# Loading each expert's weights in two transfers, up part and down part, with separate waits

## The edit

Each expert's load is split in two transfers, columns 0 to 2047 (up part) and 2048 to 3071 (down part). From expert 11 on, the up part is loaded after the up-products of the tile that used the buffer (`up_psum`), and the down part after its down-products (`y_psum`). The semaphores are now one for each of 6 tiles in rotation and each part, in place of one for each buffer. Up-products wait for up parts alone, and down-products for down parts.

```diff
--- before.py
+++ after.py
@@ -37,7 +37,8 @@
 DUP_TABLE, DUP_EARLY = 2, 5
 NGD = 6
 V_FROM = 4
-NWB = 11
+NWB, NWT = 11, 6
+UPW, WROW = 2048, 3072
 TOK = 512
 CAP = 64
 NOV = 8
@@ -258,6 +259,14 @@
                 return [(2 * i + h, slice(CAP * h, CAP * h + CAP)) for h in range(2)]
             return [(E3 + 4 * (i - E3 // 2) + q, slice(OVER * q, OVER * q + OVER)) for q in range(4)]
 
+        def taken_over(i):
+
+            return [e for e in range(NWB, E3 + NOV) if tile_of(e - NWB) == i]
+
+        def loaded(i):
+
+            return 16 * sum(len(parts(j)) for j in range(i % NWT, i + 1, NWT))
+
         small = {}
         used = [0]
 
@@ -343,9 +352,15 @@
             sp.wait_ge(S("x_ready"), NT * 0 + NT)
             for l in range(3):
                 sp.dma_start(L1W[:, l], a[f"L1_W{l}"].rearrange(chunks, p=P)).then_inc(S(f"L1W{l}_loaded"), 16)
+            def load_up(e, rows_):
+                sp.dma_start(wbuf[e % NWB][:, 0:UPW], rows_[:, 0:UPW]).then_inc(S(f"up_w{tile_of(e) % NWT}"), 16)
+
+            def load_down(e, rows_):
+                sp.dma_start(wbuf[e % NWB][:, UPW:WROW], rows_[:, UPW:WROW]).then_inc(S(f"down_w{tile_of(e) % NWT}"), 16)
+
             def load_expert(e):
-                j = e % NWB
-                sp.dma_start(wbuf[j], a["L3_w"][e]).then_inc(S(f"expert_w{j}"), 16)
+                load_up(e, a["L3_w"][e])
+                load_down(e, a["L3_w"][e])
 
             for e in range(5):
                 load_expert(e)
@@ -366,14 +381,20 @@
             sp.wait_ge(S("xe_psum"), 1)
             sp.wait_ge(S("tokens_stored"), 16 * (NT + 1))
             load_expert(10)
-            for e in range(NWB, E3):
-                sp.wait_ge(S("y_psum"), tile_of(e - NWB) + 1)
-                load_expert(e)
-            sp.wait_ge(S("over_ready"), 1)
-            for e in range(E3, E3 + NOV):
-                over_e = sp.value_load(over_id[0:1, e - E3:e - E3 + 1], min_val=0, max_val=E3 - 1)
-                sp.wait_ge(S("y_psum"), tile_of(e - NWB) + 1)
-                sp.dma_start(wbuf[e % NWB], a["L3_w"][bass.ds(over_e, 1)].rearrange("e p n -> p (e n)")).then_inc(S(f"expert_w{e % NWB}"), 16)
+            over_rows = []
+            for i in range(NTILE - 2):
+                sp.wait_ge(S("up_psum"), i + 1)
+                for e in taken_over(i):
+                    if e == E3:
+                        sp.wait_ge(S("over_ready"), 1)
+                    if e >= E3:
+                        over_e = sp.value_load(over_id[0:1, e - E3:e - E3 + 1], min_val=0, max_val=E3 - 1)
+                        over_rows.append(a["L3_w"][bass.ds(over_e, 1)].rearrange("e p n -> p (e n)"))
+                    load_up(e, over_rows[e - E3] if e >= E3 else a["L3_w"][e])
+                if i >= 1:
+                    sp.wait_ge(S("y_psum"), i)
+                    for e in taken_over(i - 1):
+                        load_down(e, over_rows[e - E3] if e >= E3 else a["L3_w"][e])
 
             def load_rest(sp, s, e, nth_):
 
@@ -856,8 +877,7 @@
                 pe.wait_ge(S("xeT_ready"), i + 1)
                 if i >= 2:
                     pe.wait_ge(S("hmid_ready"), i - 1)
-                for e, part in parts(i):
-                    pe.wait_ge(S(f"expert_w{e % NWB}"), 16 * (e // NWB + 1))
+                pe.wait_ge(S(f"up_w{i % NWT}"), loaded(i))
                 for k in range(KD):
                     for e, part in parts(i):
                         last = pe.matmul(pb[4 + i % 2][part, :], xeT[i % 2][:, k, part], w13[e % NWB][:, k, :], start=(k == 0), stop=(k == KD - 1), tile_position=(0, part.start))
@@ -874,6 +894,7 @@
 
             def down(i):
                 pe.wait_ge(S("hT8_ready"), i + 1)
+                pe.wait_ge(S(f"down_w{i % NWT}"), loaded(i))
                 if i >= 1:
                     pe.wait_ge(S("y_low_ready"), i)
                 else:
```

## What the kernel has to compute

```python
w, idx = _gate(x2, gate_w, gate_b)          # 8 experts of 64 for each token
xb = zeros((E, CAP, DIM)).at[flat_e, pos].set(x_rep, mode='drop')
h = silu(einsum('ecd,edm->ecm', xb, w1)) * einsum('ecd,edm->ecm', xb, w3)   # up-products, 512 -> 256 twice
yb = einsum('ecm,emd->ecd', h, w2)                                          # down-products, 256 -> 512
y = yb.at[flat_e, pos].get(...) * w.reshape(-1)[:, None]
return y.reshape(T, K, DIM).sum(1)
```

## Where the time went without the edit

| what | value |
|---|---|
| time, median of 3 runs (range) | 820.86 us (818.64 to 820.95) |
| profiled execution: its own time, and its span | 823.87 us, 822.4 us |
| granted TensorE clock, mean over the span | 0.862 |
| TensorE matmul busy | 640.5 us (78%) |
| VectorE, ScalarE, GpSimd busy | 508.5, 253.0, 205.2 us |
| DMA moved | 208.07 MB, mean 253 GB/s |
| transfers of one expert's weights, at this size | 54 + 18 of 1,536 KB, 15.9 and 16.1 us from issue to landing |

### Its profile

How to read it: one execution, slowest core, us unless ns; L and a number is a source line. 1 busy time by engine, 2 the same in 40 slices (tenths; PEclk the granted TensorE clock), 3 DMA queues, 4 the chain that set the end, 5 groups by cost and what they waited for, 6 DMA issues and landing times.

```text
span 822.4 us, 9497 instructions
## 1 busy us (share of the span) xinstructions
PE 640.5 (78%) x2878; PEld 319.4 (39%) x2879; DVE 508.5 (62%) x1438; ACT 253.0 (31%) x1072; POOL 205.2 (25%) x223
## 2 busy tenths in 40 slices
PE   6962346433326929998989999879999999999967
PEld 3430013111105914455455545444444444444422
DVE  4677999988779886547373244774458643443412
ACT  2104886556561331446131010211211111111111
POOL 5166787777770000000000000011111110110100
PEclk9985557755555969999999999999999999999988
DMA  8699868888757529504000002379999999999981
GB/s 329 258 382 395 294 198 253 260 260 265 241 180 275 169 83 424 183 1 154 0 1 1 0 0 77 142 309 377 421 421 420 424 421 420 421 423 419 422 358 41
DMA packets 47189, 208.07 MB, mean 253 GB/s; under 512 B 8001, under 2 KB 12609, under 8 KB 37664
## 3 DMA queue, kind: packets, MB, share of 16 engines
q1 hardware_dynamic: 27840, 145.70, 44.1%
q0 software_dynamic: 19296, 61.75, 21.7%
HBM read 199.67 MB, written 10.31 MB: 255 GB/s over the span
## 4 chain that ended last, share of the span: by engine, by line
PE 62%; POOL 10%; DMA 9%; DVE 9%; issue 8%; ACT 2%; POOLq 0%; SPq 0%; DVEq 0%
PE bank L863 14%; PE bank L547 8%; PE bank L883 7%; PE bank L901 6%; POOL R L458 4%; PE bank L751 4%; PE bank L766 4%; PE bank L667 3%; POOL score L465 3%; DMA score<-late,e_i 3%; POOL R L451 3%; PE bank L660 2%; DMA R<-L_w 2%; PE bank L852 2%; PE bank L633 2%
## 5 line engine op out<-in xcount | busy, mean ns | idle before, releaser
L1005 ACT ACTIVATE R<-R 128x128 f32<-128x128 f32 x384 | 113.0, 295 | 95.3 <-DVE R L1346 95.3
L601 PE MATMUL bank<-R 128*128 128x384 bf16 x144 | 49.9, 482 | 109.1 <-DVE R L1326 109.1
L863 PE MATMUL bank<-R 128*64 128x512 f32 (+1 forms) x432 | 108.4, 624 | 8.5 <-DMA R<-L_w 7.4
L500 POOL DMA_INDIRECT R<-tok_tab,slot_tok x33 | 33.0, 1000 | 247.8 <-DVE slot_f L1737 202.4
L547 PE MATMUL bank<-R,late 128*128 128x512 f32 x168 | 82.8, 650 | 1.0 <-DMA R<-L_Ww 1.0
L1749 DVE TENSOR_TENSOR R<-R,bank 128x256 f32<-128x256 f32 x34 | 14.3, 421 | 109.1 <-ACT R L1118 109.1
L1005 ACT ACTIVATION_READ_ACCUMULATOR R<-R 128x1 f32 x384 | 71.7, 187 | 0.0
L601 PEld LDWEIGHTS bank<-R 128*128 128x128 bf16 x144 | 13.4, 119 | 142.7 <-DVE R L1326 130.1
L465 POOL DMA_INDIRECT score<-late,e_i x48 | 58.8, 1225 | 20.2 <-issue 12.7
L489 POOL MEMSET R<- 128x512 f32 x3 | 1.6, 525 | 246.2 <-DVEq L1668 246.1
L458 POOL DMA_INDIRECT R<-tab_dst,e_i x48 | 51.4, 1071 | 18.6 <-issue 13.4
(11 more groups left out here) (380 smaller groups left out, 1128.8 us busy)
## 6 DMA issues: line engine op xcount, KB each, us to landing
R<-L_w SPq DMA_DIRECT2D x54, 1536.0 KB, 15.9
late<-L_w SPq DMA_DIRECT2D x18, 1536.0 KB, 16.1
R<-L_w SPq DMA_DIRECT2D x2, 3072.0 KB, 15.6
score<-late POOLq DMA_DIRECT2D x9, 512.0 KB, 14.2
R<-L_W SPq DMA_DIRECT2D x4, 1024.0 KB, 9.0
R<-score SPq DMA_DIRECT2D x2, 1536.0 KB, 11.0
R<-L_Ww SPq DMA_DIRECT2D x2, 1024.0 KB, 8.1
R<-L_Ww SPq DMA_DIRECT2D x1, 2048.0 KB, 14.7
```

Of the source, the lines that this page charges most:

```text
L500: pool.indirect_dma_start(out=xg[j], out_offset=None, in_=tok_tab[:, :], in_offset=bass.IndirectOffsetOnAxis(ap=slot_tok[:, i:i + 1], axis=0),
L601: last = pe.matmul(pb[s][:, 0:N], oh[:, e % 2, 0, P * s:P * s + P], oh[:, e % 2, 1, :], start=(e == 0), stop=(e == ET - 1))
L863: last = pe.matmul(pb[4 + i % 2][part, :], xeT[i % 2][:, k, part], w13[e % NWB][:, k, :], start=(k == 0), stop=(k == KD - 1), tile_positio ...
L1005: act_.activation(own, own, ACT.Copy, accum_out=w_e3[:, t, h:h + 1]).then_inc(S("heads_summed"), 1)
```

## Measured

The edit saved 1.1% of the run time.

The time fell from 820.9 us (818.64 to 823.44) to 812.44 us (808.41 to 815.39). The ratio is 0.9891, 95% interval 0.985 to 0.9931. The profiled execution has a span of 810.5 us against 822.4. Only 8.35 of these 11.9 us belong to the stage: its first up-products start at 543.15 us before and at 539.60 after, so 3.55 us were gone before any reload that the change moves.

A forecast was written before the change was run, and what follows sets the result against it. The prediction took the 64-expert stage as bound by its weight stream: 5.8 + 3.7 - 2.0 = 7.5 us, plus 1.5 for the clock, made 9 us saved, so 812.0 us, range 809.0 to 818.0.

The forecast's parts named there:

- The stream, not TensorE, is the bound: In the 64-expert stage, the weight stream at 421 GB/s sets the time, though TensorE looks busier.
- Filling the idle time ahead of the first reload: Between 549 and 557 us, earlier up-part reloads fill most of the idle DMA time, worth 5.8 us.
- Once the idle time is filled, the stream ends that much earlier: At the end of the stage's weight stream, the 5.8 us filled at its start are saved in full.
- The last up-products need not wait for three down parts: At the stage's end, up-products skip waiting for the last three experts' down parts, 1.57 MB, worth 3.7 us.
- Two pieces for a row cost 2 us: Across the stage's stream, rows in 8 KB and 4 KB pieces cost a guessed 1% of 240 us, 2 us.
- The clock stays up: At the last up-products, no long wait keeps TensorE's clock up, worth 1.5 us, at most 2.5.
- The way to the other side: In the stage's stream, smaller pieces cost 5%, 12 us, leaving 823.5 us; chance of slower 0.05.

## Review

### Why the prediction was right

The measured time is 812.44 us; 812.0 was forecast. The main cause is that the stage is bound by its stream of weights, and that the change starts the reloads 8.9 us earlier and lets the last up-products start before the last 1.57 MB have landed. The first is worth 6.5 us of stream, the second 3.7 us, and the smaller pieces take 4.7 us back. That shortened TensorE's waits for weights from 7.8 to 1.25 us, and kept its clock up for the last up-products. In the one profiled execution of each, the stage, counted from its first up-products, became 8.35 us shorter: the last up-products start 5.1 us sooner, they take 2.5 us less, and the final store ends 0.7 us sooner.

**The stream, not TensorE, is the bound: right.** Before, the DMA engines had a busy share of 1.01 at 421 GB/s for 235 us, while TensorE, busy nearly all that time, had to wait 7.39 us at the end. Cutting each load in two, with the waits and the order of before, leaves all matrix products as they are and made the kernel 5 us slower (825.95 against 821.0 us). With the change only 1.25 us of wait for weights is left, so TensorE's own chain has nearly become the bound.

**Filling the idle time ahead of the first reload is worth 5.8 us: right, slightly small.** With the up parts held back until the down-products of the tile that used their buffer, and the rest of the change kept, the last up-products start 6.5 us later, and the kernel takes 819.67 us instead of 812.44.

**Once the idle time is filled, the stream ends that much earlier: right for the change, but the prediction left out the condition.** It took the idle time as a loss at the start alone. With separate early up parts for the first 8 reloaded experts only, and whole loads behind the down-products for all others, the engines fell idle again for 4.0 us where the whole loads took over, the last wait was still 5.84 us, and the time 820.69 us, as before. A stream that runs ahead must be released ahead all the way. An estimate says why the loss comes back: two whole buffers, 3.15 MB, come free every 7.66 us, the period of a tile, and the engines need 7.9 us to move that much beside the 25 GB/s of the gathers. So a stream that runs ahead of the down-products soon waits for them, and the lead it may keep grows by only some 0.3 us a tile.

**The last up-products need not wait for three down parts, worth 3.7 us: right.** The last up part landed 3.7 us ahead of the last down part (793.17 and 796.9 us). The last down-products didn't wait for it, as forecast: they started 7.6 us after the up-products (about 10 in the forecast, where the up-products ran at a low clock), 4 us after the part had landed. With only the three last experts split and their down parts sent last, the wait fell from 7.39 to 3.78 us, and the kernel took 816.59 us against 821.0 (95% interval of the ratio 0.9918 to 0.9993).

**Two pieces for a row cost 2 us: the term that was mis-sized.** It was a guess of 1%. The pieces alone delayed the last up-products by 4.7 us. The traces give two estimates of the price. By busy time, 7,961 packets took 417 ns each for 10.9 KB before, and 15,549 took 215 ns each for 5.5 KB after, which is about 12.5 ns for each packet beside its bytes. A row of 12 KB at 27 bytes a nanosecond is 455 ns, so a second packet adds 2.7%, somewhat above the fall from 421 to 412 GB/s. By the delay, 4.7 us on 16 engines for the 144 further packets of each of 61 reloads is 8.6 ns a packet. The Trainium skill (DMA: Bandwidth & Descriptors, Why small descriptors are slow (HBM only)) has a fixed overhead of about 3 cycles for each packet beside its beats of 32 bytes, and 32 bytes of metadata for each DMA operation; by that page a further packet on 384 beats would be an estimated 0.8 to 1.0%, or 2 to 2.5 us. The runs have about twice that, 4.7 us.

**The clock stays up, worth 1.5 us of at most 2.5: right, and the whole 2.54 us came.** The up-products of the last tile took 3.64 us at a granted clock of 1.00 (2.4 GHz), against 6.18 us at 0.57 before, mostly the lower level (1.2 GHz), behind a wait of 7.39 us. The Trainium skill (TensorE: Matmul & The Clock Gate, Part 1: The HAM clock gate) gives the gate these two levels, the lower one after idleness; the trace agrees, with 0.50 before the change in the five microseconds from 800 us on, in which that wait ended.

In the sum, 2.7 us too few were charged for the pieces. The fill and the clock gave 0.7 and 1.0 us more than forecast, and the end of the output's store 0.7 us: from the start of the last sum of the output to the end of the span it takes 3.8 to 4.5 us in the six profiles, in no order that fits the edits. The measured terms of the stream, 6.5 + 3.7 - 4.7 = 5.5 us, lie near the 5.1 us by which the last up-products came sooner. So the agreement to 0.4 us owes something to errors that cancel, and to luck: the four times of the change spread from 808.41 to 815.39 us. The way to the other side, pieces that cost the stream 5% (12 us), had the right mechanism at over twice its size: the pieces cost 4.7 us, and alone they made the kernel 0.5% slower.

What stays open: the length ahead of the stage. The first up-products start between 539.1 and 544.5 us in the profiles of six kernels, one each, in no order that fits the edits; the two profiled spans, 11.9 us apart, overstate the change for that reason, and the medians are 8.5 us apart.

### What to carry to other kernels

A stage whose DMA engines are full needs no fewer waits in its middle: look for idle engines before its first transfer, and for bytes that the last consumer waits for without need. Where buffers are refilled as they come free, an earlier start paid here only with buffers that were also released earlier all the way, by freeing each part of a buffer with its own last reader. Charge smaller pieces by a price for each packet, taken from two kernels with different packet sizes, and don't guess it.

### What the runs showed of the hardware

- A packet of the sync engine's queue costs an estimated 9 to 12.5 ns beside its bytes (8.6 from the delay of 4.7 us by the pieces alone; 12.5 from a fit to two means, 417 ns for 10.9 KB and 215 ns for 5.5 KB). Cutting rows of 12 KB in 8 and 4 KB slowed the stream from 421 to 412 or 413 GB/s, 2%.
- In these profiles, one of each kernel, the clock was down behind TensorE's waits for weights of 7.39, 5.84, 5.11 and 4.32 us and up behind those of 3.78, 2.88 and 1.25 us. With the change's up parts held back, where both kinds occur, it was 0.56 in the five microseconds from 787 us on, behind the 4.32, and 1.00 behind the 2.88. The same last up-products took 6.18, 6.07 and 5.51 us behind the first three and 3.64 us behind the last three. So the first 3.6 us taken off the wait of 7.39 us brought another 2.5 us, and the next 2.5 us brought nothing beside themselves.
- The clock also differs in stretches that no edit touched. One group of 24 products of an earlier stage, in the timeline before and after, had a granted clock of 0.87 and of 1.00:

```profile
397.81 12.02 PE L547 MATMUL bank<-R,late 128*128 128x512 f32 x24
```

```profile
395.61 10.51 PE L568 MATMUL bank<-R,late 128*128 128x512 f32 x24
```

  Another group of 16 took 3.31 us before and 1.83 us after, at 265.9 and 266.3 us, with a clock of 0.50 and of 0.98. The two differences add to 3.0 us; the stage started 3.55 us earlier.
